# An LSTM step with i's weights stationary, and half of tanh(c) formed by ACT from g, i and f

## The chip, the cores and the metric
One core of one Trainium2 chip runs the kernel. The metric is the device time of one execution in microseconds (us). TensorE is written PE, VectorE DVE, ScalarE ACT, GpSimd POOL, SyncE SP; PEld is TensorE's weight load.

## The reference, cut to what matters
Two recurrent layers with residuals over x of shape (2, 1024, 256): an LSTM, and a layer of spiking neurons on its sum with x.

```python
def step(carry, xw_t):                  # LSTM, 1024 times, 2 rows of 256
    prev_h, prev_c = carry
    a = xw_t + prev_h @ Wh              # xw = x @ Wx + b, Wh 256 x 1024
    i, f, o = sigmoid of a's first three quarters; g = tanh(a[:, 3 * Hdim:])
    next_c = f * prev_c + i * g
    next_h = o * jnp.tanh(next_c)
x = x + lstm(x)
def step(carry, wx_t):                  # spikes, 1024 times
    ut = a * (ut - st) + (1.0 - a) * (wx_t + st @ Vz)
    st = (ut - 1.0 > 0)
x = x + spikes(x)
```

Nothing of step t + 1 of the LSTM can start before h of step t. The spiking layer runs some five steps behind the LSTM, between its operations.

## The kernel before, in words
Everything is kept by unit: partition p and a half k (0 or 1) name one of the 256 units, and the free dimension holds k and the batch b, so that h, c and the gates are tiles of 128 x 4. Sigmoid is made from tanh: h_pad holds twice h, c_half half of c, and the factors 0.5 are put into scales and biases.

Time goes in chunks of STEPS = 4 steps, s = 0 to 3. Semaphores count by TICK = 2 a step and CHUNK = 8 a chunk. Each engine has its own queue in program order; the order is written by hand, and semaphores tie the queues together.

- PE, `pe_lstm`: adds h @ Wh to what already stands in the PSUM banks for this chunk. f and i come from `product`, in which h is the stationary operand and the weights move: the result has the batch rows on partitions, so each needs a turn (a transpose of 32 x 32 blocks by DVE) to come to units. g and o come from `product_unit`, in which the weights are stationary and h's two columns move: no turn. A matmul of f32 makes two records in the trace, so `product` has 16 and `product_unit` 32. Then `pe_rec` (spikes @ V) and `pe_next` (a part of x @ Wx for the next chunk), `pe_y` at s = 0.
- DVE, `dve_scan`: turn of f (L365), turn of i (L367), the forget product (tanh f + 1) * c_half (L389), two scans (L395), one for each half, that multiply and add in three steps a lane: 2c = (tanh i + 1) * g + forget. Then `dve_h` (L411): h = (tanh o + 1) * tanh c, one for each half, and `dve_rest`/`dve_spike`: turn of rec (L333), `dve_c` (L415), spikes (L356), u (L358). In steps 1, 2 and 3 a turn of wy, g_next or o_next stands in `dve_h` ahead of h.
- ACT, `act_chunk`: tanh of f (L468), tanh of i and g in one activation (L472), tanh of o (L478), and two tanh of c (L482), one for each half. In step 3 it copies f_next into the f bank (L476) between L472 and L478, and after the step i_next, g_next and o_next into theirs (L485, L489, L492). Those copies are what the next chunk's products add to: f_next and so on hold x @ Wx + b. i_next and f_next are taken out of PSUM by ACT (L460, L465), g_next and o_next by DVE's turns; POOL adds the biases (L541, L546).
- POOL, `pool_chunk`, runs in its chunk's order: y_new, x, decay and left of the spiking layer, out, and the biases. `left` of slot 2 (L518) waits for `scan_parts` of step 3, that is for its tanh of i and g and its forget product; the bias of o_next stands behind it in the queue.
- PE's second half of the f product waits for h of half 1, the first only for half 0:

```python
for k, signal in enumerate((h0_ready, h1_ready)):
    pe.wait_ge(signal, t + 1)
    last = product(f_ps, ROWS, lambda k: h_left(slot, k, at), wh_sb, False, F, halves=(k,))
```

Of the kernel before, what the change touches and what calls it, by code (L numbers as in the profile page):

```python
# [12 lines left out]
C = 32  # L13
# [20 lines left out]
WARM_UPS, WARM_SEEDS, WARM_TAIL, WARM_COLS = 14, 2, 2, 512  # L34
# [15 lines left out]
BIAS_FI, BIAS_GO, COND, ALPHA = 0, 2 * HB, 2 * HB + 2 * HALVES, 2 * HB + 2 * HALVES + KB  # L50
ALPHA_ROW, SMALL = ALPHA + HALVES, ALPHA + HALVES + HID

def build(nc, x, small, wx, wh, wt, v, eye, noteye, out):
    with ExitStack() as ctx:  # L54
# [42 lines left out]
        c_half = sb("c_half", [128, KB])  # L97
        to = sb("to", [128, KB])


        scan_in = sb("scan_in", [128, 2, HALVES + 1, BATCH, 3])
        scan_line = scan_in[:, :, :, :, :].rearrange("p n k b s -> p (n k b s)")
        add_line, mul_line = (scan_line[:, lo:lo + 3 * KB] for lo in (1, 3 * (KB + BATCH)))
        scan_add, scan_mul = (a.rearrange("p (m s) -> p m s", s=3) for a in (add_line, mul_line))
        ig_tanh = scan_in[:, :, 0:HALVES, :, 2]
# [3 lines left out]
        f_next = sb("f_next", [128, HB])  # L109
        i_next = sb("i_next", [128, HB])  # L110
        g_next = sb("g_next", [128, HALVES, C])
        o_next = sb("o_next", [128, HALVES, C])
# [15 lines left out]
        f_ps, i_ps, o_bank = bank("f_ps"), bank("i_ps"), bank("o_ps")  # L128


        pair_ps = ctx.enter_context(nc.psum_tensor("pair_ps", [128, 2, 512], F32))
        unit_ps, g_bank = pair_ps[:, 0], pair_ps[:, 1]
        it_ps, c_tanh = unit_ps[:, 0:HB], pair_ps[:, :, 2 * HB:2 * HB + BATCH]
        ig_ps = pair_ps[:, :, 0:HB].rearrange("p n (k r) -> p n k r", r=C)
        scan_flat = pair_ps[:, :, HB:HB + 3 * BATCH]
        scan = scan_flat.rearrange("p k (b s) -> p k b s", s=3)[:, :, :, 2]
        g_ps, o_ps = (b[:, 0:HALVES * C].rearrange("p (k r) -> p k r", r=C)[:, :, 0:ROWS] for b in (g_bank, o_bank))
# [50 lines left out]
        i_taken = sem("i_taken")  # L188
# [44 lines left out]

        def product_unit(ps, right, w, gate, cols, start=False):
            for m in range(HALVES):
                for k in range(HALVES):
                    for j in range(GROUPS):
                        lo = gate + 128 * m + C * j
                        last = nc.tensor.matmul(ps[C * j:C * (j + 1), m, cols], w[:, k, lo:lo + C], right(k),  # L239
                                                start=start and m == 0 and k == 0, stop=k == HALVES - 1,  # L240
                                                skip_group_check=True)
            return last

        def pe_first_seeds(pe):

            pe.wait_ge(x_doubled, CHUNK)
            product(f_ps, ROWS, lambda k: x_seed[:, k, :], wx_sb, True, F).then_inc(first_seeded, 1)
            product(i_ps, ROWS, lambda k: x_seed[:, k, :], wx_sb, True, I).then_inc(first_seeded, 1)
            product_unit(o_ps, lambda k: x_seed[:, k, :], wx_sb, O, slice(0, ROWS), True).then_inc(first_seeded, 1)
            pe.wait_ge(g_doubled, 1)  # L250
            product_unit(g_ps, lambda k: x_seed[:, k, :], wx_sb, G, slice(0, ROWS), True).then_inc(first_seeded, 1)

        def pe_x(ps, gate, halves=range(HALVES)):

# [51 lines left out]
        def pe_lstm(pe, t0, s):  # L306
# [31 lines left out]
        def dve_spike(dve, s, w0, ending, lstm=True):  # L338
# [13 lines left out]
            if lstm and slot != STEPS - 2:  # L352
                dve_c()
# [8 lines left out]
        def dve_scan(dve, s, w0, spiking):  # L362
# [3 lines left out]
            dve.wait_ge(i_summed, t + TICK)  # L366
            nc.vector.transpose(it_ps, i_ps[:, 0:HB]).then_inc(ig_parts, 1)  # L367
            w1 = w0 + 2 * CHUNK
            if s == 2 and not isinstance(w1, int):
                w1 = nc.snap(w1)  # L370

# [464 lines left out]
```

## Time and profile before

| what | value |
|---|---|
| median of 3 runs | 1921.17 us (1920.93 to 1922.2) |
| profiled execution, its own time | 1921.01 us |
| its span, first to last instruction | 1919.2 us |
| mean granted TensorE clock | 0.997 |
| busy: PE, PEld, DVE, ACT, POOL | 1792.3, 1610.1, 1747.4, 1042.6, 1043.5 us |
| LSTM steps | 1024 in 256 chunks of 4 |

How to read it: busy time is the union of instruction times on one engine. Times of instructions are given as start and length; "x16" stands for 16 instructions merged into one line, from the first's start to the last's end. What is given in brackets is the engine's idle time ahead of the line and what ended it. The ends of matmuls are modelled. PEclk is the granted clock as a share of full speed (2.4 GHz).

### The profile page before, as it was taken

The page shows a single profiled execution, that of the slowest core. Times are in us where ns is not written, and L with a number is a line of the kernel's source. Part 1 is how long each engine was busy: PE and PEld are TensorE (multiplying, and loading weights), DVE is VectorE, ACT ScalarE, POOL GpSimd, SP SyncE. Part 2 cuts the span into 40 slices and gives each one's busy share as a digit, 9 for nine tenths or more (in the row PEclk, how much of TensorE's full clock was granted, in tenths as well). Part 3 has the DMA queues.
Part 4 walks back from the last instruction along what each step waited for, and adds up shares of the span by engine and source line. Part 5 has one row for each costly group of instructions (what it writes and reads, how often), then busy time and mean ns, then how long its engine had stood idle before and what let it go on. Part 6 is the DMA issues. An engine that isn't in the chain of part 4 may idle for free. (4 is left out here: it accounts for less than half of the span.)

```text
span 1919.2 us, 317895 instructions
## 1 busy us (share of the span) xinstructions
PE 1792.3 (93%) x135384; PEld 1610.1 (84%) x135384; DVE 1747.4 (91%) x12058; ACT 1042.6 (54%) x6660; POOL 1043.5 (54%) x4881
## 2 busy tenths in 40 slices
PE   7999999999999999999999999999999999999998
PEld 6888888888888888888888888888888888888886
DVE  5999999999999999999999999999999999999997
ACT  3555555555555555555555555555555555555554
POOL 4555555555555555555555555555555555555554
PEclk8999999999999999999999999999999999999999
DMA  2000000000000000000000000000000000000000
GB/s 73 3 2 2 2 2 2 2 2 2 2 2 2 2 2 2 2 2 2 2 2 2 2 2 2 2 2 2 2 2 2 2 2 2 2 2 2 2 2 3
DMA packets 74895, 7.76 MB, mean 4 GB/s; under 512 B 73984, under 2 KB 74112, under 8 KB 74624
## 3 DMA queue, kind: packets, MB, share of 16 engines
q1 hardware_dynamic: 74736, 7.38, 2.8%
q10 hardware_dynamic: 144, 0.20, 0.0%
q8 instruction: 6, 0.10, 0.0%
q14 instruction: 9, 0.07, 0.0%
HBM read 5.45 MB, written 2.10 MB: 4 GB/s over the span
## 5 line engine op out<-in xcount | busy, mean ns | idle before, releaser
L229 PE MATMUL f_ps<-wh_sb,h_pad 128*8 128x64 f32 x16384 | 423.0, 220 | 111.7 <-DVE h_pad L411 95.0
L239 PE MATMUL o_ps<-h_pad,wh_sb 128*32 128x2 f32 x32768 | 483.0, 174 | 2.7 <-issue 2.7
L229 PEld LDWEIGHTS f_ps<-wh_sb,h_pad 128*8 128x8 f32 x16384 | 235.9, 88 | 277.0 <-DVE h_pad L411 244.6
L239 PE MATMUL pair_ps<-h_pad,wh_sb 128*32 128x2 f32 x32768 | 464.1, 173 | 0.5 <-ACT pair_ps L489 0.5
L468 ACT ACTIVATE tf<-rec_ps 128x4 f32<-128x4 f32 x1024 | 177.8, 174 | 499.6 <-DVE rec_ps L365 499.6
L229 PE MATMUL rec_ps<-v_sb,spikes 128*2 128x64 f32 x16464 | 418.0, 218 | 7.9 <-DVE spikes L356 4.3
L239 PEld LDWEIGHTS pair_ps<-h_pad,wh_sb 128*32 128x32 f32 x32768 | 420.4, 111 | 0.9 <-ACT pair_ps L489 0.7
L229 PE MATMUL i_ps<-wh_sb,h_pad 128*8 128x64 f32 x16384 | 417.8, 219 | 0.0
L239 PEld LDWEIGHTS o_ps<-h_pad,wh_sb 128*32 128x32 f32 x32768 | 397.4, 108 | 2.9 <-issue 2.9
L395 DVE TENSOR_TENSOR_SCAN pair_ps<-scan_in 128x6 f32<-128x6 f32 x2048 | 273.6, 179 | 56.5 <-ACT scan_in L472 0.9
L411 DVE SCALAR_TENSOR_TENSOR h_pad<-to,pair_ps 128x2 f32<-128x2 f32 x2048 | 255.1, 156 | 46.1 <-ACT pair_ps L482 12.8
L229 PEld LDWEIGHTS i_ps<-wh_sb,h_pad 128*8 128x8 f32 x16384 | 285.6, 90 | 0.0
L365 DVE STREAM_TRANSPOSE rec_ps<-f_ps 128x64 f32<-128x64 f32 x1024 | 271.8, 265 | 12.5 <-PE f_ps L229 6.0
L498 POOL TENSOR_TENSOR decay<-u,a_unit 128x4 f32<-128x4 f32 x1024 | 204.6, 200 | 129.1 <-DVE u L358 129.0
L367 DVE STREAM_TRANSPOSE pair_ps<-i_ps 128x64 f32<-128x64 f32 x1024 | 271.5, 265 | 0.5 <-PE i_ps L229 0.5
L482 ACT ACTIVATE pair_ps<-pair_ps 128x2 f32<-128x2 f32 x2048 | 256.6, 157 | 5.2 <-DVE pair_ps L395 0.3
L333 DVE STREAM_TRANSPOSE rec<-rec_ps 128x64 f32<-128x64 f32 x1024 | 249.4, 244 | 2.1 <-PE rec_ps L229 1.7
L229 PEld LDWEIGHTS rec_ps<-v_sb,spikes 128*2 128x2 f32 x16464 | 230.7, 83 | 10.3 <-DVE spikes L356 5.3
L518 POOL TENSOR_TENSOR left<-left_wy,decay 128x4 f32<-128x4 f32 x768 | 153.6, 200 | 151.1 <-ACT scan_in L472 80.2
L478 ACT ACTIVATE to<-o_ps 128x4 f32<-128x4 f32 x1024 | 177.9, 174 | 83.4 <-PE o_ps L239 3.6
L472 ACT ACTIVATE scan_in<-pair_ps 128x8 f32<-128x8 f32 x1024 | 186.0, 182 | 51.1 <-PE pair_ps L239 1.3
L263 PE MATMUL gi_ps<-wx_sb,x_seed 128*8 128x64 f32 x8192 | 209.9, 220 | 0.0
(87 smaller groups left out, 2499.1 us busy)
## 6 DMA issues: line engine op xcount, KB each, us to landing
x_load<-x SPq DMA_DIRECT2D x257, 8.0 KB, 1.6
out<-out_unit SPq DMA_DIRECT2D x256, 8.0 KB, 1.4
wx_sb<-wx SPq DMA_DIRECT2D x1, 1024.0 KB, 5.1
wh_sb<-wh SPq DMA_DIRECT2D x1, 1024.0 KB, 7.7
eye_sb<-eye SPq DMA_DIRECT2D x1, 256.0 KB, 3.8
v_raw<-v SPq DMA_DIRECT2D x1, 256.0 KB, 3.7
noteye_sb<-noteye SPq DMA_DIRECT2D x1, 256.0 KB, 4.3
wt_raw<-wt SPq DMA_DIRECT2D x1, 256.0 KB, 5.2
```

Source lines behind the costliest of these rows:

```text
L229: last = nc.tensor.matmul(ps[C * j:C * j + rows, 0:HB], left(k), w[:, k, lo:lo + HB], start=start and k == 0, stop=k == HALVES - 1, skip_g ...
L239: last = nc.tensor.matmul(ps[C * j:C * (j + 1), m, cols], w[:, k, lo:lo + C], right(k), start=start and m == 0 and k == 0, stop=k == HALVE ...
L263: last = nc.tensor.matmul(ps[C * j:C * j + ROWS, 0:HB], x_seed[:, k, :], cols, start=k == 0, stop=k == HALVES - 1, skip_group_check=True)
L333: return nc.vector.transpose(unit.rearrange("p k r -> p (k r)"), ps[:, 0:HALVES * C])
L365: nc.vector.transpose(ft_ps, f_ps[:, 0:HB]).then_inc(ft_ready, 1)
L367: nc.vector.transpose(it_ps, i_ps[:, 0:HB]).then_inc(ig_parts, 1)
L395: nc.vector.tensor_tensor_scan(scan_flat[:, k, :], mul_line[:, lanes], add_line[:, lanes], 0.0, ALU.mult, ALU.add).then_inc(signal, 1)
L411: nc.vector.scalar_tensor_tensor(out=h_of(s + 1, k), in0=gate_o[:, k, :], scalar=1.0, in1=c_tanh[:, k, :], op0=ALU.add, op1=ALU.mult).then ...
L472: nc.scalar.activation(ig_tanh, ig_ps[:, :, :, lo:hi], ACT.Tanh, scale=0.25).then_inc(scan_parts, 1)
L478: nc.scalar.activation(by_half(to[:, :]), o_ps[:, :, lo:hi], ACT.Tanh, scale=0.25).then_inc(h_parts, 1)
L482: nc.scalar.activation(c_tanh[:, k, :], scan[:, k, :], ACT.Tanh, scale=0.5).then_inc(signal, 1)
L498: nc.gpsimd.tensor_tensor(decay[:, :], u[:, :], a_unit[:, :], ALU.mult).then_inc(decay_ready, 1)
```

## The change
i is made as g and o are: `product_unit` with its weights stationary, its tanh (ti) by an ACT instruction of its own, ahead of the tanh of f, and no turn. DVE turns ti into (tanh i + 1) / 2 in a column of the scan's input; the forget product reads c_half from PSUM, where the new scan leaves it (a third step of each lane multiplies by 0.5), so `dve_c` goes. The tanh of c of half 0 no longer waits for the scan: ACT forms tanh(g * i + forget) with scale and bias taken from columns of SBUF, one value for each partition, so one activation for each of the two batch columns. The scan is one of 12 elements, and only half 1's tanh of c reads it. o is made by halves, half 0 into the f bank behind the turn of f (PE waits for `ft_ready`), its tanh ahead of the pair, half 1's tanh behind it. The f bank and half 0 of the o bank are refilled by one copy of 72 columns in step 3, between the pair and the tanh of o's half 1, which so waits for o_next's bias. The turns of wy, g_next and o_next move behind the turn of f; i_next is now made by a turn in step 2 ahead of h, and not by ACT. PE issues two 128x512 zero products at the end of step 3. On POOL the bias of i_next moves behind that of g_next.

```diff
@@ PE
             gate_set(i_set)
-            product(i_ps, ROWS, lambda k: h_left(slot, k, at), wh_sb, False, I).then_inc(i_summed, TICK)
+            product_unit(i_ps, lambda k: h_of(slot)[:, k, :], wh_sb, I, slice(at, at + BATCH)).then_inc(i_parts, 1)
             gate_set(g_set)
-            if s > 0:
-                pe.wait_ge(forget_parts, TICK * t + 1)
-            product_unit(g_ps, ...).then_inc(ig_parts, 1)
+            product_unit(g_ps, ...).then_inc(g_summed, TICK)
+            pe.wait_ge(ft_ready, t + 1)
+            product_half(o0_ps, 0, ...).then_inc(o_summed, 1)
             gate_set(o_set)
-            product_unit(o_ps, ...).then_inc(o_summed, TICK)
+            product_half(o1_ps, 1, ...).then_inc(o_summed, 1)
@@ pe_next
+            if s == 3:
+                pe.wait_ge(i_turned, w0 + 2 * CHUNK)
+                pe.wait_ge(g_turned, w0 + 2 * CHUNK)
+                pe_zeros(gi_ps, WARM_LAST)
@@ DVE
-            dve.wait_ge(i_summed, t + TICK)
-            nc.vector.transpose(it_ps, i_ps[:, 0:HB]).then_inc(ig_parts, 1)
...
+            dve.wait_ge(i_parts, t + TICK)
+            nc.vector.tensor_scalar(scan_mul[:, :, 1], ti[:, :], 0.5, 0.5, ALU.mult, ALU.add).then_inc(forget_parts, 1)
+            dve.wait_ge(forget_parts, t + TICK)
+            nc.vector.scalar_tensor_tensor(out=scan_add[:, :, 1], in0=tf[:, :], scalar=1.0, in1=c_half,
+                                           op0=ALU.add, op1=ALU.mult).then_inc(lane_parts, 1)
+            dve.wait_ge(lane_parts, t + TICK)
+            nc.vector.tensor_tensor_scan(scan, ...).then_inc(c_ready, 1)
@@ ACT
+                act.wait_ge(i_parts, TICK * t + 1)
+                nc.scalar.activation(by_half(ti[:, :]), i_ps[:, :, lo:hi], ACT.Tanh, scale=0.25).then_inc(i_parts, 1)
                 act.wait_ge(ft_ready, t + 1)
                 nc.scalar.activation(by_half(tf[:, :]), batch_rows(ft_ps),
                                      ACT.Tanh, scale=0.25).then_inc(forget_parts, 1)
-                act.wait_ge(ig_parts, TICK * (t + 1))
-                nc.scalar.activation(ig_tanh, ig_ps[:, :, :, lo:hi], ACT.Tanh, scale=0.25).then_inc(scan_parts, 1)
+                act.wait_ge(g_summed, TICK * (t + 1))
+                nc.scalar.activation(by_half(scan_add[:, :, 0]), g_ps[:, :, lo:hi],
+                                     ACT.Tanh, scale=0.25).then_inc(lane_parts, 1)
+                act.wait_ge(o_summed, TICK * t + 1)
+                nc.scalar.activation(to[:, 0:BATCH], o0_ps[:, lo:hi], ACT.Tanh, scale=0.25).then_inc(h0_parts, 1)
+                act.wait_ge(lane_parts, TICK * (t + 1))
+                for b in range(BATCH):
+                    lane = nc.scalar.activation(c_tanh[0][:, b:b + 1], scan_add[:, b, 0:1], ACT.Tanh,
+                                                scale=scan_mul[:, b, 1:2], bias=scan_add[:, b, 1:2])
+                lane.then_inc(h0_parts, 1)
                 if s == STEPS - 1:
                     act.wait_ge(f_next_ready, w0 + CHUNK)
-                    nc.scalar.activation(f_ps[:, 0:HB], f_next[:, :], ACT.Copy).then_inc(f_set, CHUNK)
+                    act.wait_ge(h0_parts, w0 + CHUNK - 1)
+                    act.wait_ge(o_next_ready, w0 + CHUNK)
+                    nc.scalar.activation(f_ps[:, 0:HB + ROWS], fo_next[:, 0:HB + ROWS], ACT.Copy).then_inc(f_set, CHUNK)
                 act.wait_ge(o_summed, TICK * (t + 1))
-                nc.scalar.activation(by_half(to[:, :]), o_ps[:, :, lo:hi], ...).then_inc(h_parts, 1)
-                for k, (ready, count, signal) in enumerate(...):
-                    act.wait_ge(ready, count)
-                    nc.scalar.activation(c_tanh[:, k, :], scan[:, k, :], ACT.Tanh, scale=0.5).then_inc(signal, 1)
+                nc.scalar.activation(to[:, BATCH:KB], o1_ps[:, lo:hi], ACT.Tanh, scale=0.25).then_inc(h1_parts, 1)
+                act.wait_ge(c_ready, t + 1)
+                nc.scalar.activation(c_tanh[1], scan_c[:, BATCH:KB, 1], ACT.Tanh).then_inc(h1_parts, 1)
```

## Rows read from the trace of the kernel before

**Rows 1.** The page's busy shares; source view of the tanh of f, ns min/median/max.
```profile
PE 1792.3 (93%) x135384; PEld 1610.1 (84%) x135384; DVE 1747.4 (91%) x12058; ACT 1042.6 (54%) x6660; POOL 1043.5 (54%) x4881
...
L468 ACT ACTIVATE tf<-rec_ps x1024: 156/174/175, 10.6 to 1907.6; 128x4 f32<-128x4 f32 x171
```
**Rows 2.** Timeline of one step, s = 2: start us, length us, engine, line.
```profile
1005.20 0.41 PE L229 MATMUL f_ps<-wh_sb,h_pad 128*8 128x64 f32 x16
...
1005.43 0.41 PE L229 MATMUL i_ps<-wh_sb,h_pad 128*8 128x64 f32 x16
...
1005.65 0.44 PE L239 MATMUL pair_ps<-h_pad,wh_sb 128*32 128x2 f32 x31
1005.68 0.27 DVE L365 STREAM_TRANSPOSE rec_ps<-f_ps 128x64 f32<-128x64 f32 x1
...
1005.90 0.27 DVE L367 STREAM_TRANSPOSE pair_ps<-i_ps 128x64 f32<-128x64 f32 x1
...
1005.94 0.45 PE L239 MATMUL o_ps<-h_pad,wh_sb 128*32 128x2 f32 x31
1005.98 0.17 ACT L468 ACTIVATE tf<-rec_ps 128x4 f32<-128x4 f32 x1 [0.41 <-DVE rec_ps L365]
...
1006.20 0.18 ACT L472 ACTIVATE scan_in<-pair_ps 128x8 f32<-128x8 f32 x1
1006.21 0.17 DVE L389 SCALAR_TENSOR_TENSOR scan_in<-tf,c_half 128x4 f32<-128x4 f32 x1
...
1006.41 0.27 DVE L395 TENSOR_TENSOR_SCAN pair_ps<-scan_in 128x6 f32<-128x6 f32 x2
...
1006.48 0.17 ACT L478 ACTIVATE to<-o_ps 128x4 f32<-128x4 f32 x1
...
1006.62 0.25 ACT L482 ACTIVATE pair_ps<-pair_ps 128x2 f32<-128x2 f32 x2
1006.81 0.25 DVE L411 SCALAR_TENSOR_TENSOR h_pad<-to,pair_ps 128x2 f32<-128x2 f32 x2
...
1007.02 0.41 PE L229 MATMUL f_ps<-wh_sb,h_pad 128*8 128x64 f32 x16
```
**Rows 3.** Timeline of step 3 of a chunk: ACT's refills of the banks, POOL.
```profile
1000.72 0.18 ACT L472 ACTIVATE scan_in<-pair_ps 128x8 f32<-128x8 f32 x1
...
1000.79 0.22 ACT L476 ACTIVATE f_ps<-f_next 128x64 f32<-128x64 f32 x1
...
1000.98 0.20 POOL L518 TENSOR_TENSOR left<-left_wy,decay 128x4 f32<-128x4 f32 x1 [0.19 <-ACT scan_in L472]
...
1001.49 0.22 POOL L546 TENSOR_TENSOR o_next<-o_next,bias_go 128x16 f32<-128x16 f32 x1 [0.32 <-DVE o_next L333]
...
1001.75 0.19 ACT L489 ACTIVATE pair_ps<-g_next 128x16 f32<-128x16 f32 x1 [0.20 <-DVE c_half L415]
...
1001.91 0.19 ACT L492 ACTIVATE o_ps<-o_next 128x16 f32<-128x16 f32 x1
```
**Rows 4.** Timeline of POOL, two operations back to back.
```profile
1005.09 0.20 POOL L509 TENSOR_TENSOR left<-rest,wy 128x4 f32<-128x4 f32 x1 [0.17 <-DVE wy L333]
1005.24 0.22 POOL L511 TENSOR_TENSOR left_wy<-threshold,wy 128x16 f32<-128x16 f32 x1
```
**Rows 5.** Groups by line and form: busy us, mean ns, idle before.
```profile
L415 DVE TENSOR_SCALAR c_half<-pair_ps 128x4 f32<-128x4 f32 x1024 | 133.9, 131 | 0.0
...
L691 ACT ACTIVATE wx_sb<-wx_sb 128x512 f32<-128x512 f32 x1 | 0.6, 629 | 3.6 <-DMA wx_sb<-wx 3.6
...
L687 ACT ACTIVATE tf<-idle_bf 128x4 f32<-128x4 bf16 x1 | 0.2, 205 | 0.0
```
**Rows 6.** Windows: busy of PE, PEld, DVE, ACT, POOL, granted clock, DMA share, GB/s.
```profile
26.00:28.00 2.00, 1.48 (x114) 1.30 (x110) 1.29 (x7) 0.79 (x5) 1.76 (x5) 0.88 0.00 0
28.00:30.00 2.00, 2.00 (x102) 1.89 (x96) 0.96 (x8) 0.49 (x4) 0.79 (x4) 0.50 0.05 8
```
**Rows 7.** Timeline of PE at the lower clock.
```profile
28.61 0.69 PE L229 MATMUL f_ps<-wh_sb,h_pad 128*8 128x64 f32 x16
```

More of the change, by code:

```diff
@@ L96, in build @@
         tf = sb("tf", [128, KB])
-        c_half = sb("c_half", [128, KB])
+        ti = sb("ti", [128, KB])
         to = sb("to", [128, KB])
[L101 to L110, printed above, removed]
+        scan_add = sb("scan_add", [128, KB, 3])
+        scan_mul = sb("scan_mul", [128, KB, 3])
+        fo_next = sb("fo_next", [128, HB + HALVES * C])
+        f_next, o_next = fo_next[:, 0:HB], fo_next[:, HB:].rearrange("p (k r) -> p k r", r=C)
+        i_next = sb("i_next", [128, HALVES, C])
         g_next = sb("g_next", [128, HALVES, C])
-        o_next = sb("o_next", [128, HALVES, C])
         y_new = sb("y_new", [128, HALVES, ROWS])
@@ L126, in build @@
         out_unit = sb("out_unit", [128, HALVES, ROWS])
[L128 to L137, printed above, removed]
+        f_ps, c_bank, o_bank, i_bank, g_bank = (bank(name) for name in ("f_ps", "c_ps", "o_ps", "i_ps", "g_ps"))
+        scan = c_bank[:, 0:3 * KB]
+        scan_c = scan.rearrange("p (m s) -> p m s", s=3)
+        c_half = scan_c[:, :, 2]
+        c_tanh = [b[:, 2 * HB:2 * HB + BATCH] for b in (i_bank, c_bank)]
+        i_ps, g_ps = (b[:, 0:HALVES * C].rearrange("p (k r) -> p k r", r=C)[:, :, 0:ROWS] for b in (i_bank, g_bank))
+        o0_ps, o1_ps = f_ps[:, HB:HB + ROWS], o_bank[:, 0:ROWS]
         rec_ps = bank("rec_ps")
@@ L232, in product, with product_half @@
             return last
-        def product_unit(ps, right, w, gate, cols, start=False):
[L235 to L242, printed above, removed]
+        def product_half(ps, m, right, w, gate, cols, start=False):
+            for k in range(HALVES):
+                for j in range(GROUPS):
+                    lo = gate + 128 * m + C * j
+                    last = nc.tensor.matmul(ps[C * j:C * (j + 1), cols], w[:, k, lo:lo + C], right(k),
+                                            start=start and k == 0, stop=k == HALVES - 1,
+                                            skip_group_check=True)
+            return last
+        def product_unit(ps, right, w, gate, cols, start=False):
+            product_half(ps[:, 0, :], 0, right, w, gate, cols, start)
+            return product_half(ps[:, 1, :], 1, right, w, gate, cols)
         def pe_first_seeds(pe):
@@ L400, in dve_h @@
             gate_o = by_half(to[:, :])
-            if spiking and s == 1:
-                turn_wy()
             if s == 2:
-                turn(g_next[:, :, :], g_seed).then_inc(g_turned, CHUNK)
-            if s == 3:
-                turn(o_next[:, :, :], o_seed).then_inc(o_turned, CHUNK)
-            for k, (parts, signal) in enumerate(((h_parts, h0_ready), (c1_parts, h1_ready))):
+                dve.wait_ge(i_multiplied, w0 + CHUNK)
+                dve.wait_ge(i_set, w0 + CHUNK)
+                turn(i_next[:, :, :], i_seed).then_inc(i_turned, CHUNK)
+            for k, (parts, signal) in enumerate(((h0_parts, h0_ready), (h1_parts, h1_ready))):
                 dve.wait_ge(parts, t + TICK)
-                nc.vector.scalar_tensor_tensor(out=h_of(s + 1, k), in0=gate_o[:, k, :], scalar=1.0, in1=c_tanh[:, k, :],
+                nc.vector.scalar_tensor_tensor(out=h_of(s + 1, k), in0=gate_o[:, k, :], scalar=1.0, in1=c_tanh[k],
                                                op0=ALU.add, op1=ALU.mult).then_inc(signal, 1)
-        def dve_c():
-            nc.vector.tensor_scalar(by_half(c_half[:, :]), scan, 0.5, None, ALU.mult).then_inc(forget_parts, 1)
         def dve_prepare(dve, s):
@@ L454, in batch_rows @@
                     return unit.rearrange("p (m r) -> p m r", r=C)[:, :, lo:hi]
-                if s == 2:
-                    act.wait_ge(i_set, w0 + CHUNK)
-                    act.wait_ge(i_multiplied, w0 + CHUNK)
-                    nc.scalar.activation(i_next[:, :], i_seed, ACT.Copy).then_inc(i_taken, CHUNK)
                 if s == 3:
@@ L489, in act_chunk @@
             nc.scalar.activation(g_ps, g_next[:, :, 0:ROWS], ACT.Copy).then_inc(g_set, CHUNK)
[L490 to L492 removed]
+            act.wait_ge(h1_parts, w0 + CHUNK)
+            nc.scalar.activation(o1_ps, o_next[:, 1, 0:ROWS], ACT.Copy).then_inc(o_set, CHUNK)
         def pool_decay(pool, v):
```

189 lines of the change are left out of this document (89 added, 100 removed).

## The prediction
> **What bounds the kernel now.** First the page's busy shares and the tanh of f, which runs once a step [rows 1]. No engine is full all the time, yet the 1024 steps come (1907.6 - 10.6) / 1023 = 1.854 us apart. So the time is that of a chain which goes round once a step. Then one step in order of time [rows 2]. From one f product (1005.20) to the next (1007.02) are 1.82 us. The other 0.03 us of the mean are start-up and small disturbances, and I leave them as they are. All times from here on are us after the start of an f product.
>
> The chain: f product 0 to 0.41; DVE's turn of f 0.48 to 0.75; its turn of i behind it 0.70 to 0.97; tanh of i and g in one activation 1.00 to 1.18; two scans, starting 1.21 and 1.30; two tanh of c, from 1.42 and 1.51; two h, from 1.61 and 1.70; next f at 1.82. Beside it tanh of f runs 0.78 to 0.95, and DVE's forget product 1.01 to 1.18. So both branches reach the scan together: taking out only the turn of i gains little unless the forget product comes earlier too.
>
> Handovers read there [rows 2]: PE to DVE 0.07, DVE to ACT 0.03, ACT to DVE 0.03, DVE to its own next instruction through a semaphore 0.03, PE to ACT 0.09 (o ends 1006.39, its tanh starts 1006.48), DVE to PE 0.05. The f product is 16 records in 0.23 us of issue (1005.20 to 1005.43), so its second half, which needs h of half 1, starts 0.11 after its first. What sets a step is therefore the later of "h0 + 0.11" and "h1". Today: h0 is done at 1.61 + 0.16 = 1.77, PE starts 1.82, second half at 1.93. I follow this point, the start of the second half, from 0.11 to 1.93: the step of 1.82.
>
> **The front of the step: +0.12 us.** The i product now has 32 records like g's. From g's row they take 0.44 + 0.01 (31 of them, then one) [rows 2]. It starts at 0.23 and ends at 0.68. ACT gets it 0.09 later: tanh of i 0.77 to 0.94. It stands ahead of the tanh of f in ACT's queue, so that one starts 0.07 to 0.09 behind it, at 0.85, where it starts at 0.78 today (0.07 is the interval of [rows 3], 1000.72 to 1000.79; 0.09 is that of the two tanh of c: 0.25 for a pair of 0.16 each). DVE's new tensor_scalar on i waits for ti: 0.97, and takes 0.13 like today's one for c_half [rows 5], to 1.10. The forget product waits for it through a semaphore: 1.13 to 1.30, against 1.18 today. So although the turn of i (0.27) is gone, a product that ends later, a PE-to-ACT handover and a second DVE operation in a row take its place. Bounds: +0.06 to +0.17 (each of the handover, the scalar operation and the forget product may be 0.02 shorter or longer).
>
> The DVE turns for the next chunk (wy, g, o; 0.24 each) move behind the turn of f. They start at 0.48 + 0.22 = 0.70 and end at 0.94, before ti is done at 0.94 + 0.03. They cost nothing as long as ti covers them. The turn of i_next (step 2) runs in front of h0, from some 0.1 behind the scan's start for 0.24, to about 1.67, and h0 waits longer than that. dve_c, 0.13, is gone. It lay behind h and gives nothing, since the turn of f starts 0.07 after PE's last record, that is, it waits for PE.
>
> **The back of the step: +0.31 us.** Today: end of forget product 1.18, second half 1.93, so 0.75. Afterwards, with the forget product done at 1.30, ACT starts the first one-column tanh at 1.33. These two differ from every activation in the trace: scale and bias are columns of SBUF, one value per partition, instead of constants. No row shows what that costs. Below nothing is excluded, as the same computation is done and more is read. Lower bound zero: 0.17 long, like the small tanh with one side in SBUF [rows 2] (0.205 with both there [rows 5]), next start 0.09 later. Upper bound: each operand costs as much as a whole small activation, 0.16 (four of them in the chain, 0.28 a step more than I take, 2690 us). I take one issue interval of ACT, 0.09, for each operand, since each is one more read of a column ahead of the work, and 0.09 is what ACT needs from start to start for such a small read with its work [rows 2]. The two operands are needed in both instructions. So start to start is 0.09 + 0.18 = 0.27 and one is 0.17 + 0.18 = 0.35 long. First 1.33 to 1.68, second 1.60 to 1.95; h0 1.98 to 2.14; PE 2.19, its second half by issue 2.30. Behind them in ACT's queue: tanh of o half 1 from 1.87 (o is long summed), tanh of c half 1 from 1.96 to 2.12 (the scan of 12 elements starts at 1.33 and takes at most the 0.27 of today's two, so 1.60), h1 2.15 to 2.31, PE 2.36. The later one counts: 2.36. That is 1.06 behind the forget product, 0.31 more than today.
>
> The Trainium skill, "ScalarE: Activation LUTs", section "What ACT_TABLE_LOAD costs", states that every [128,1] pointer operand adds about 93 ns to an ACTIVATE. No row here has such an operand, and the page's fixed part with constants, 186 ns plus 0.833 ns an element, gives 0.61 us for the 512-element copy, which took 0.63 [rows 5]. By the page the sum would come to what I have taken; without its 93 ns it would be that of the second rival.
>
> **Step 3 of each chunk: +0.16 us.** The copy of f_next and o_next into the f bank stood behind the i and g tanh and before o was summed, where ACT had time (1000.79 to 1001.00, [rows 3]). Now it stands between the pair and the tanh of o half 1. It waits for o_next with bias. That POOL makes behind `left`, which waits for the forget product of this very step: 1.30 + 0.08 (`left` at 1000.98, behind an ACT end at 1000.90) = 1.38; the next POOL operation 0.15 later [rows 4], 0.22 long: 1.75; to ACT some 0.05, as from DVE to PE: 1.80. ACT is free of the pair only at 1.87, so POOL is just hidden. The copy then holds ACT for 0.07 to 0.22; I take 0.16, the interval of the two refills of 16 columns at 1001.75 and 1001.91. All behind it is 0.16 later. Without the operands' price the cover is gone: ACT would be free at 1.51 and wait until 1.80, and this step would lose 0.29 + 0.16 = 0.45.
>
> **PE.** It waits for the turn of f (0.75 + 0.05) before o's first half: free after g at 0.77, so 0.80 to 0.94, and the second to 1.07; rec waits for the scalar operation, 1.15 to 1.38; the next chunk's products, up to 0.47 (32 records), end at 1.85. The next f starts at 2.19. The two 512-column zero products of step 3 fit too. PE's extra work is hidden.
>
> **The sum.** 1024 x (0.12 + 0.31) = 440, 256 x 0.16 = 41, together +481 us. Against the profiled execution's 1921.0 (its span is 1919.2; the median of the runs is 1921.2) that gives 2402; I say 2400. The front's bounds move it by -61 and +51, and 0.02 of the back by 20: 2320 to 2475.
>
> **Rivals.**
> *One price for both operands* (they are fetched together): interval 0.18. Second half at 2.36 - 0.18 = 2.18, so +0.25 a step. In step 3 POOL decides: 1.80 instead of 1.69, plus 0.16. 256 + 69: 2246 us. For it: nothing in the rows speaks of two reads. 0.13.
> *The operands are free.* First tanh 1.33, second 1.42, o 1.51, c half 1 from 1.60 (1.63 if the scan takes its whole 0.27) to 1.76; h1 1.79 to 1.95; PE 2.00: +0.07 a step, +0.45 in step 3: 72 + 115, 2108 us. Against it: what is read must come from somewhere. 0.13.
> *The clock.* PE's granted clock is 1 but for the start-up. There it fell to 0.50, its lower level of 1.2 GHz, behind a stretch in which PE was busy for 1.48 of 2.00 us [rows 6]. The new steps leave it idle from 1.6 or 1.85 to 2.19. In that state an f product takes 0.69 [rows 7] instead of 0.41, and it lies in the chain: at least 0.28 x 1024 = 287 us more, 2690 us, if the clock stays down. Against it: the start-up also has a longer gap ahead of that stretch. 0.07.
> *Faster.* The turn of i is what keeps the scan back, and the forget product no longer waits for it or for ti: done at 1.18 as today; operands free, ACT at 0.07. Then tanh at 1.21 and 1.28, o 1.35, c half 1 1.42 to 1.58, h1 1.77, PE 1.82: 0.11 less a step, -113, and in step 3 +41: 1849 us. It decides when the forget product ends by about 1.2; with step 3 waiting for POOL as worked out above (+115) it is 1923, no gain. Against it is the order in ACT's queue, ti before tf, and the two DVE operations in a row. 0.04.
>
> **Chances and range.** Likeliest case 0.61, one price 0.13, free 0.13, clock 0.07, faster 0.04, and 0.02 for a balance near nothing. 2090 to 2480 holds most of the first three, about 8 in 10. A measurement of this kernel can tell 0.2% (4 us) from no change. Faster 0.04, same 0.02, slower 0.94.
>
> **What the new profile would show.** The one-column activations 0.35 long and 0.27 apart (0.17 and 0.09 if free); the tanh of i at 0.77 and the forget product at 1.13 behind the f product; the tanh of c half 1 right behind the tanh of o half 1, and waiting for ACT's queue, not for the scan; f products 2.25 apart, 2.41 after step 3; in step 3 the copy of 72 columns between the pair and o, with POOL's o bias ending just before it. PE's wait ahead of f released by h of half 1. I am wrong if the pair is short, if the tanh of i comes before the f turn ends, or if the granted clock is not near 1.

## The result, and the profile after

| | median, us | lowest to highest | beside before, us | ratio, 95% interval |
|---|---|---|---|---|
| the change | 2504.84 (4 runs) | 2497.23 to 2505.71 | 1921.05 | 1.303, 1.3003 to 1.3056 |

The change makes the kernel 583.8 us slower. I had forecast 2400 us with a range up to 2480, so the size was 105 us short. The side was right, and so was the chain of the ordinary step. What put the time outside the range are two terms that the sum did not have: PE's clock, taken as near 1, and instructions that ACT has to fetch again in every round of its loop.

The page of the changed kernel comes first: span, busy shares, PE's clock in 40 slices, an instruction queue, and two groups of section 5 (busy us, mean ns | idle before, releaser).

```profile
span 2502.9 us, 351749 instructions
...
PE 2217.7 (89%) x152296; PEld 1875.6 (75%) x152296; DVE 1693.4 (68%) x10266; ACT 1564.5 (63%) x9476; POOL 1011.0 (40%) x4882
...
PEclk8999899999899999888999999999999988999889
...
q14 instruction: 165, 1.35, 0.2%
...
L471 ACT ACTIVATE i_ps<-scan_add,scan_mul 128x1 f32<-128x1 f32 x2048 | 644.1, 346 | 13.7 <-DVE scan_add L391 8.7
...
L388 DVE TENSOR_SCALAR scan_mul<-ti 128x4 f32<-128x4 f32 x1024 | 175.0, 171 | 163.1 <-ACT ti L459 109.2
```

Against [rows 1], ACT's busy share rises from 54 to 63%, but no engine is full: still a chain sets the step. There are two lines that I had not looked for. PE's clock has eights in it, and queue q14, which brings instructions, has 165 packets of 1.35 MB.

Next, one undisturbed step (s = 0) in order of time, from f product to f product; it answers to [rows 2].

```profile
1506.64 0.45 PE L224 MATMUL f_ps<-wh_sb,h_pad 128*8 128x64 f32 x16 [0.29 <-DVE h_pad L410]
...
1506.91 0.44 PE L234 MATMUL i_ps<-h_pad,wh_sb 128*32 128x2 f32 x31
...
1507.45 0.17 ACT L459 ACTIVATE ti<-i_ps 128x4 f32<-128x4 f32 x1 [0.90 <-PE i_ps L234]
...
1507.54 0.17 ACT L461 ACTIVATE tf<-rec_ps 128x4 f32<-128x4 f32 x1
...
1507.66 0.17 DVE L388 TENSOR_SCALAR scan_mul<-ti 128x4 f32<-128x4 f32 x1
...
1507.86 0.16 DVE L391 SCALAR_TENSOR_TENSOR scan_add<-tf,c_ps 128x4 f32<-128x4 f32 x1
...
1508.06 0.24 DVE L395 TENSOR_TENSOR_SCAN c_ps<-scan_mul,scan_add 128x12 f32<-128x12 f32 x1
1508.06 0.63 ACT L471 ACTIVATE i_ps<-scan_add,scan_mul 128x1 f32<-128x1 f32 x2
...
1508.63 0.15 ACT L481 ACTIVATE to<-o_ps 128x2 f32<-128x2 f32 x1
1508.68 0.16 ACT L484 ACTIVATE c_ps<-c_ps 128x2 f32<-128x2 f32 x1
1508.72 0.16 DVE L410 SCALAR_TENSOR_TENSOR h_pad<-to,i_ps 128x2 f32<-128x2 f32 x1 [0.42 <-ACT i_ps L471]
1508.87 0.16 DVE L410 SCALAR_TENSOR_TENSOR h_pad<-to,c_ps 128x2 f32<-128x2 f32 x1
1508.93 0.39 PE L224 MATMUL f_ps<-wh_sb,h_pad 128*8 128x64 f32 x11 [0.31 <-DVE h_pad L410]
```

The step is 2.29 us. Both columns of the pair take 0.63 together. The tanh of o half 1 and of c half 1 stand right behind it, though the scan (L395) had ended at 1508.30, almost 0.4 us before: it is ACT's queue that they wait for.

Over all 1024 steps the medians by s = 0, 1, 2, 3, taken from one tanh of f to the next, are 2.31, 2.29, 2.29, 2.43 us, a chunk of 9.32; before they are 1.86, 1.83, 1.83, 1.84, a chunk of 7.36. The difference over 256 chunks is 256 x 1.96 = 502 us. The other 82 us are not in the ordinary step. Once in 32 steps there is this, in the timeline of the changed kernel:

```profile
1560.57 0.16 ACT L492 ACTIVATE o_ps<-fo_next 128x8 f32<-128x8 f32 x1
...
1562.27 0.17 ACT L459 ACTIVATE ti<-i_ps 128x4 f32<-128x4 f32 x1 [1.54 <-issue]
...
1562.70 0.61 PE L224 MATMUL rec_ps<-v_sb,spikes 128*2 128x64 f32 x16 [0.95 <-DVE scan_mul L388]
...
1563.75 0.62 PE L224 MATMUL f_ps<-wh_sb,h_pad 128*8 128x64 f32 x16
```

"issue" says that ACT waited for nothing that the profile shows. The second half of the step's f product had started at 1560.60. In the undisturbed step the tanh of i came 0.66 us behind that point (1506.79 and 1507.45), so here it would have stood at 1561.26; it came 1.01 us late. ACT's loop has 8 chunks in its body, 32 steps, and this is the first activation of a new round. The trace has such a stall at each of the 31 starts of a round from the second on, 0.85 to 1.2 us over the step's median and 29 us in all. Behind the stall PE's products are longer (f 0.62 instead of 0.45), and the windows of 10 us show why. Columns: window, its length, busy us of PE, PEld, DVE, ACT, POOL (instructions), granted clock, DMA share, GB/s.

```profile
1550.00:1560.00 10.00, 8.97 (x616) 7.15 (x612) 6.93 (x42) 6.84 (x40) 4.29 (x21) 1.00 0.02 2
1560.00:1570.00 10.00, 8.78 (x523) 8.39 (x524) 5.74 (x36) 4.72 (x32) 3.03 (x15) 0.66 0.02 3
1570.00:1580.00 10.00, 8.93 (x673) 7.54 (x669) 7.20 (x44) 6.72 (x41) 4.42 (x21) 1.00 0.02 2
...
1640.00:1650.00 10.00, 9.71 (x578) 9.00 (x578) 6.54 (x40) 5.55 (x37) 3.67 (x18) 0.66 0.01 2
```

PE was idle for 0.95 us in the stalled step, and then part of the window runs at the lower level, 1.2 GHz: a mean of 0.66. The next such window, 1640 to 1650, follows the next stall. The 10 us behind each of the 31 stalls have a mean granted clock between 0.56 and 0.83.

### The profile page after: what moved, and what is told of

It is laid out like the page before. It is cut to its first block, busy times and chain, and to the rows that moved or that the text cites. A ratio compares the mean times of both kernels' runs of the same rounds, so it can differ in the third digit from the quotient of the medians.

```text
span 2502.9 us, 351749 instructions
## 1 busy us (share of the span) xinstructions
PE 2217.7 (89%) x152296; PEld 1875.6 (75%) x152296; DVE 1693.4 (68%) x10266; ACT 1564.5 (63%) x9476; POOL 1011.0 (40%) x4882
## 3 DMA queue, kind: packets, MB, share of 16 engines
q14 instruction: 165, 1.35, 0.2%
## 4 chain that ended last, share of the span: by engine, by line
PE 51%; ACT 31%; issue 10%; DVE 7%; DMA 0%; ACTq 0%; DVEq 0%; POOL 0%; SPq 0%; POOLq 0%
ACT i_ps L471 19%; PE f_ps L224 18%; PE g_ps L234 13%; PE i_ps L234 11%; DVE h_pad L410 6%; ACT scan_add L464 6%; ACT to L467 5%; PE rec_ps L224 3%; PE f_ps L234 2%; PE gi_ps L263 1%; PE yfo_ps L263 1%; PE o_ps L234 1%; DVE scan_add L391 1%; DVE scan_mul L388 0%; ACT ti L459 0%
## 5 line engine op out<-in xcount | busy, mean ns | idle before, releaser
L459 ACT ACTIVATE ti<-i_ps 128x4 f32<-128x4 f32 x1024 | 177.9, 174 | 798.4 <-PE i_ps L234 782.5
L471 ACT ACTIVATE i_ps<-scan_add,scan_mul 128x1 f32<-128x1 f32 x2048 | 644.1, 346 | 13.7 <-DVE scan_add L391 8.7
L234 PE MATMUL g_ps<-h_pad,wh_sb 128*32 128x2 f32 x32768 | 496.7, 176 | 1.5 <-issue 1.5
L234 PE MATMUL i_ps<-h_pad,wh_sb 128*32 128x2 f32 x32768 | 483.6, 175 | 1.2 <-issue 1.2
L234 PEld LDWEIGHTS i_ps<-h_pad,wh_sb 128*32 128x32 f32 x32768 | 453.3, 116 | 1.3 <-issue 1.3
L234 PEld LDWEIGHTS g_ps<-h_pad,wh_sb 128*32 128x32 f32 x32768 | 415.5, 112 | 1.6 <-issue 1.6
L234 PE MATMUL f_ps<-h_pad,wh_sb 128*32 128x2 f32 x16384 | 342.4, 178 | 1.6 <-issue 1.6
L388 DVE TENSOR_SCALAR scan_mul<-ti 128x4 f32<-128x4 f32 x1024 | 175.0, 171 | 163.1 <-ACT ti L459 109.2
L234 PEld LDWEIGHTS f_ps<-h_pad,wh_sb 128*32 128x32 f32 x16384 | 259.0, 113 | 1.7 <-issue 1.7
L395 DVE TENSOR_TENSOR_SCAN c_ps<-scan_mul,scan_add 128x12 f32<-128x12 f32 x1024 | 204.1, 199 | 40.0 <-ACT scan_add L464 1.8
```

What stands on the lines that cost most here:

```text
L234: last = nc.tensor.matmul(ps[C * j:C * (j + 1), cols], w[:, k, lo:lo + C], right(k), start=start and k == 0, stop=k == HALVES - 1, skip_gr ...
L388: nc.vector.tensor_scalar(scan_mul[:, :, 1], ti[:, :], 0.5, 0.5, ALU.mult, ALU.add).then_inc(forget_parts, 1)
L395: nc.vector.tensor_tensor_scan(scan, scan_mul[:, :, :].rearrange("p m s -> p (m s)"), scan_add[:, :, :].rearrange("p m s -> p (m s)"), 0.0 ...
L459: nc.scalar.activation(by_half(ti[:, :]), i_ps[:, :, lo:hi], ACT.Tanh, scale=0.25).then_inc(i_parts, 1)
L471: lane = nc.scalar.activation(c_tanh[0][:, b:b + 1], scan_add[:, b, 0:1], ACT.Tanh, scale=scan_mul[:, b, 1:2], bias=scan_add[:, b, 1:2])
```

## The experiments

All were run beside the kernel before, on the same chip as it; each ratio is to it. A "4" at the end of a name stands for a loop of 4 chunks on ACT instead of 8. Kernels with that edit are compared with one another. pair_const4, pair_bias4, pool_first4 and no_scalar4 leave out a part of the computation, as said with each, and serve to price it; they are no kernels to use.

### The size of ACT's loop: act4, before_act16

```diff
-DVE_CHUNKS, DVE_FIRST, ACT_CHUNKS = 7, 3, 8
+DVE_CHUNKS, DVE_FIRST, ACT_CHUNKS = 7, 3, 4      # act4, on the changed kernel
+DVE_CHUNKS, DVE_FIRST, ACT_CHUNKS = 7, 3, 16     # before_act16, on the kernel before
```

> The changed kernel with ACT's loop body of 4 chunks instead of 8, nothing else. Theory: the longer body of the changed kernel is fetched anew in each of ACT's 32 rounds; that is the stall of about 1 us in front of the tanh of i once in 32 steps, and the granted clock falls behind it only because PE stands still. Then both go: 29 us of stalls and some 50 us of slower steps less, about 2420 us, clock near 1, few packets in the instruction queue. Rival 1, the branch itself costs the time: 64 rounds instead of 32, about 2590 us. Rival 2, the clock falls from the idle time that every step now has: only the 29 us go, about 2475 us, clock still near 0.93.

> The kernel before with ACT's loop body of 16 chunks instead of 8, nothing else. Theory (a body that outgrows what ACT holds is fetched anew each round, about 1 us, and the clock falls behind each such stall): 16 rounds of 1.0 to 2.5 us, 1935 to 1960 us, over 100 packets in the instruction queue. Rival (the stall of the changed kernel has to do with its new waits or operands): no change, 1921 us.

act4: 2439.50 us (2435.54 to 2440.50), ratio 1.269 (1.2669 to 1.2711), 65 us less from a loop count alone. That is between my theory (about 2420 us, clock near 1) and rival 2 (about 2475 us): the clock rose from 0.935 to 0.978 only. before_act16: 1930.91 us (1930.27 to 1931.78), ratio 1.0051 (1.0034 to 1.0068). The instruction queue on the pages of before, act4 and before_act16, in this order:

```profile
q14 instruction: 9, 0.07, 0.0%
```
```profile
q14 instruction: 7, 0.06, 0.0%
```
```profile
q14 instruction: 118, 0.97, 0.2%
```

With a long body instructions are brought again and again, with a short one they are not, in both kernels. So the 165 packets of the changed kernel, some five for each of 32 rounds, belong to its ACT loop; ACT went from 6660 [rows 1] to 9476 instructions over the run. What a refetch costs differs. Here it is about 1 us of wait a round, 29 us in all, and the other 36 of the 65 us are left for the clock behind it. In the old kernel it is only 9.6 us over 16 rounds, some 0.6 us each, and the clock stayed at 0.995. My expectation there, 1935 us or more, was too high.

### The zero products and the clock: zero_last4, zero_three4

```diff
-                pe_zeros(gi_ps, WARM_LAST)      # zero_last4; zero_three4: WARM_LAST = 3 instead of 2
```

> act4 without the two 512-column zero products at the end of step 3. Theory (the clock fell in the changed kernel only behind ACT's stall, and idle time of the size of a normal step does no harm): as act4, about 2440 us, clock 0.97 to 0.98. Rival (the idle time of these steps is near what makes the clock fall, and the zero products hold it): clock at 0.9 or below, over 2500 us.

> The changed kernel with ACT's body of 4 chunks and three 512-column zero products in step 3 instead of two. Theory (what lies between 2439.5 us and the 1024 undisturbed steps, about 9.31 us a chunk, is the granted clock of 0.978, and PE's activity in these products holds it): the clock rises to 0.99 or more and the time falls to 2395 to 2425 us. Rival (the third product ends after h0 and so delays the next f product by up to 0.2 us a chunk, and the clock is as high as it will be): 2440 to 2490 us, clock 0.98.

zero_last4: 2596.13 us (2584.84 to 2659.36), ratio 1.3514 (1.3481 to 1.3547), mean granted clock 0.796 in the profiled execution of 2584.84 us. Its four executions differ much: three took 2584.84 to 2601.17 us, the fourth 2659.36 at a clock of 0.674. zero_three4: 2424.97 us (2423.86 to 2426.72), ratio 1.2624 (1.2603 to 1.2645), clock 0.99. act4 between them has two products, 0.978. The clock in 40 slices of zero_last4, act4 and zero_three4:

```profile
PEclk6777888887888677777787888787888888878677
```
```profile
PEclk7999999999999999999999999999999999999998
```
```profile
PEclk8999999999999999999999999999999999999998
```

My theory for zero_last4 fell: the ordinary idle time of the new steps does bring the clock down, and the two products that the change adds are what holds it. Taking them out costs 157 us by the medians (152 with the fourth execution left aside), a third one gives 14.5 back, and in the trace of zero_three4 step 3 stays at its 2.43 us, so the third one too is hidden behind the pair. At 2425 us the kernel is 504 us above before: the 502 us of the ordinary steps. So 583.8 = 504 + 14.5 for the clock that two products don't hold + 65 for the stalls and the clock behind them. The three terms add up by construction, as each is the difference of two of the runs; what bears the account out is that the 504 agree with the 502 read from the steps.

### The price of a column operand: pair_const4, pair_bias4, scan_both4

```diff
                 lane = nc.scalar.activation(c_tanh[0][:, b:b + 1], scan_add[:, b, 0:1], ACT.Tanh,
-                                            scale=scan_mul[:, b, 1:2], bias=scan_add[:, b, 1:2])
+                                            scale=1.0)                               # pair_const4
+                                            scale=1.0, bias=scan_add[:, b, 1:2])     # pair_bias4
@@ scan_both4: in place of the pair
+                act.wait_ge(c_ready, t + 1)
+                nc.scalar.activation(c_tanh[0], scan_c[:, 0:BATCH, 1], ACT.Tanh).then_inc(h0_parts, 1)
```

> As act4, and the two one-column activations take a constant scale and no bias, so half 0 of tanh of c is not formed from i and f; queues, waits and counts stay. Theory (each of the two column operands costs about 0.09 us in length and in interval): the pair is 0.17 long and 0.09 apart, 0.38 a step less, then the scan or the queue decides; step 3 waits for POOL's bias of o_next: steps of 1.90 and once 2.35, about 2110 us. Rival (a one-column activation from SBUF into PSUM is slow by itself): like act4, about 2420 us.

> As act4, and the two one-column activations take their bias from a column but a constant scale, so half 0 is formed without i. Theory (every operand its own price): 0.26 long, 0.18 apart, 0.19 a step less than act4, in step 3 less, since POOL decides there: about 2270 us. Rival (one price for both operands together): like act4, about 2420 us.

> As act4, but half 0's tanh of c is one activation of two columns that waits for the scan, as half 1's does; everything else of the change stays. Theory (the pair is the cost of the back of the step, the front and step 3 the rest): steps of about 2.01, step 3 waits for POOL, 2.33: about 2190 us, still far above 1921. Rival (the pair is the whole cost): about 1920 us.

| kernel | us (range) | ratio (95%) | clock | one of the pair, ns | regular step, step 3 |
|---|---|---|---|---|---|
| act4, two columns | 2439.50 (2435.54 to 2440.50) | 1.269 (1.2669 to 1.2711) | 0.978 | 346 | 2.29, 2.43 |
| pair_bias4, one | 2299.44 (2292.77 to 2301.28) | 1.1948 (1.1928 to 1.1968) | 0.970 | 255 | 2.11, 2.42 |
| pair_const4, none | 2158.08 (2154.97 to 2165.42) | 1.1237 (1.1216 to 1.1258) | 0.984 | 165 | 1.93, 2.42 |
| scan_both4, no pair | 2248.33 (2244.36 to 2253.67) | 1.1695 (1.1672 to 1.1717) | 0.981 | | 2.04, 2.42 |

The group of L471 on the pages of pair_const4 and of pair_bias4:

```profile
L471 ACT ACTIVATE i_ps<-scan_add 128x1 f32<-128x1 f32 x2048 | 271.8, 165 | 5.9 <-DVE scan_add L391 2.5
```
```profile
L471 ACT ACTIVATE i_ps<-scan_add 128x1 f32<-128x1 f32 x2048 | 457.5, 255 | 6.1 <-DVE scan_add L391 2.7
```

165, 255, 346 ns: each column operand adds 0.09 us to each activation, and as much to the interval. The busy sums say the same: 0.27, 0.45 and 0.63 us a step for the pair. The regular step loses 0.18 us with the first operand taken out and 0.18 with the second. This is the price that I took. The Trainium skill, "ScalarE: Activation LUTs", section "What ACT_TABLE_LOAD costs", gives about 93 ns for each such operand; the traces agree, with 90 and 91 ns. And scan_both4 shows what going round the scan is worth: the plain way, half 0's tanh of c from the scan as well, is 191 us faster than the pair that was to be early. The pair starts as early as the scan, but the scan takes 0.20 us of DVE and the pair 0.63 of ACT. All three times are above what I had expected: 2158 us for 2110 (pair_const4), 2299 for 2270 (pair_bias4) and 2248 for 2190 (scan_both4). For pair_const4 and scan_both4, where I had given steps, most of that is in the steps: 1.93 and 2.42 for 1.90 and 2.35, and 2.04 (2.08 at s = 1) and 2.42 for 2.01 and 2.33. Why they are that much longer is not shown.

### POOL's place in step 3: pool_first4

```diff
@@ on pair_const4
-            pool_left(pool, 2, t0 - STEPS + 2, more)
             if more:
                 pool_unit_bias(pool, o_next, 2, o_turned, o_next_ready, t0)
+            pool_left(pool, 2, t0 - STEPS + 2, more)
```

> pair_const4 (constant operands, ACT's body of 4 chunks) with POOL's bias of o_next ahead of `left` in its queue instead of behind it. Theory (without the price of the operands, step 3 waits for that bias, which waits for the forget product): step 3 goes from 2.42 to about 2.10, 256 x 0.32 = 82 us less than pair_const4, about 2076 us. Rival (the copy of 72 columns is what step 3 pays for): no change, about 2158 us.

2060.76 us (2059.49 to 2061.29), ratio 1.0725 (1.0707 to 1.0743): 97 us less than pair_const4, where I had expected 82. Step 3 of pair_const4 and then of pool_first4, in their timelines:

```profile
1301.55 0.27 ACT L471 ACTIVATE i_ps<-scan_add 128x1 f32<-128x1 f32 x2
1301.60 0.20 POOL L518 TENSOR_TENSOR left<-left_wy,decay 128x4 f32<-128x4 f32 x1 [0.30 <-DVE scan_add L391]
1301.75 0.22 POOL L546 TENSOR_TENSOR fo_next<-fo_next,bias_unit 128x16 f32<-128x16 f32 x1
1302.08 0.23 ACT L479 ACTIVATE f_ps<-fo_next 128x72 f32<-128x72 f32 x1 [0.26 <-POOL fo_next L546]
```
```profile
1300.05 0.21 POOL L546 TENSOR_TENSOR fo_next<-fo_next,bias_unit 128x16 f32<-128x16 f32 x1
1300.19 0.27 ACT L471 ACTIVATE i_ps<-scan_add 128x1 f32<-128x1 f32 x2
1300.23 0.20 POOL L518 TENSOR_TENSOR left<-left_wy,decay 128x4 f32<-128x4 f32 x1
1300.39 0.22 ACT L479 ACTIVATE f_ps<-fo_next 128x72 f32<-128x72 f32 x1
```

With a short pair ACT waits for the bias that stands behind `left`. With the bias first, step 3 falls from 2.42 to 2.09 us, 84 us over 256 chunks; the rest of the 97 is not in the medians, and the clock, 0.993 instead of 0.984, may be its cause. The 0.16 that remain above the regular 1.93 are the copy's: it starts 0.20 behind the pair and waits for nothing. In the changed kernel this wait is hidden under the long pair: there the bias was in at 1503.75 and the copy began at 1503.90.

### DVE's operation on i: no_scalar4

```diff
@@ on scan_both4
-            nc.vector.tensor_scalar(scan_mul[:, :, 1], ti[:, :], 0.5, 0.5, ALU.mult, ALU.add).then_inc(forget_parts, 1)
...
@@ ACT writes tanh i into the scan's column itself
-                nc.scalar.activation(by_half(ti[:, :]), i_ps[:, :, lo:hi], ACT.Tanh, scale=0.25).then_inc(i_parts, 1)
+                nc.scalar.activation(by_half(scan_mul[:, :, 1]), i_ps[:, :, lo:hi], ACT.Tanh, scale=0.25).then_inc(forget_parts, 1)
```

> scan_both4 without DVE's tensor_scalar on i: ACT writes the tanh of i straight into the scan's column, so i's factor is tanh i and not (tanh i + 1) / 2. Theory (that operation and its two handovers keep the forget product back, and so the scan; PE's g product is next): the scan 0.09 earlier, 92 us less than scan_both4, about 2155 us. Rival (the scan waits for g or for the tanh of f anyway): no change, about 2248 us.

2120.76 us (2119.91 to 2120.76), ratio 1.1038 (1.102 to 1.1056): 127.6 us below scan_both4, more than the 92 that I expected. The regular step is 1.93 us, step 3 2.32. Some 0.11 us a step is the operation and its handover, 112 us over the run by the medians; the clock, 0.993 instead of 0.981, may be the cause of the rest.

### What is left of the idea: mend4, mend_bare4

i with stationary weights and no turn, but none of the parts priced above. tanh i goes into the scan as an addend (four elements a lane: 1, 1 + tanh i, g times that plus forget, half of it), so that DVE has one operation less in front of the scan than before.

```diff
@@ mend4, on no_scalar4 with pool_first4's order
-                nc.scalar.activation(by_half(scan_mul[:, :, 1]), i_ps[:, :, lo:hi], ACT.Tanh, scale=0.25).then_inc(forget_parts, 1)
+                nc.scalar.activation(by_half(scan_add[:, :, 1]), i_ps[:, :, lo:hi], ACT.Tanh, scale=0.25).then_inc(forget_parts, 1)
...
+                nc.scalar.activation(by_half(scan_mul[:, :, 2]), g_ps[:, :, lo:hi],
+                                     ACT.Tanh, scale=0.25).then_inc(lane_parts, 1)
...
+                act.wait_ge(c_ready, t + 1)
+                nc.scalar.activation(c_tanh[0], scan_c[:, 0:BATCH, 2], ACT.Tanh, scale=0.5).then_inc(h0_parts, 1)
+                act.wait_ge(c_ready, t + 1)
+                nc.scalar.activation(c_tanh[1], scan_c[:, BATCH:KB, 2], ACT.Tanh, scale=0.5).then_inc(h1_parts, 1)
                 if s == STEPS - 1:     # the copy of 72 columns behind both
@@ mend_bare4, on mend4
-                pe_zeros(gi_ps, WARM_LAST)
```

> The changed kernel without what the earlier runs priced: no operand columns, no scalar operation of DVE on i, POOL's o bias ahead of left, the copy behind the last tanh of c, ACT's body 4 chunks. A lane of the scan now has four elements (1; 1 + tanh i; g times that plus forget, which is 2c; half of it), all the reference's values. Both halves' tanh of c come from the one scan, in ACT's order tanh of i, f, g, o half 0, o half 1, c half 0, c half 1. Theory (what then remains is the i product with its 32 records, whose end moves g's back by some 0.04, and the one scan that serves both halves): steps of 1.86 to 1.92 us, 1935 to 1990 us, no faster than before. Rival (the turn of i, dve_c and the scalar operation being gone from DVE, the chain is now shorter than the old one): steps below 1.80 us, under 1900 us.

> mend4 without the two zero products of step 3. In mend4 the f product after step 3 starts 0.33 us behind h of half 0 instead of 0.21, and PE is busy for 97% of the span. Theory (in the shorter steps the zero products are no longer hidden: they end behind h0 and hold the f product; the copy of 72 columns allows it some 0.04 us earlier): step 3 falls from 2.03 to 1.97 to 2.01 us, and as PE is busy enough without them the clock stays at 0.98 or more: 2010 to 2030 us. Rival (what the zero products do for the clock they do here too): the clock falls below 0.95 and the time rises above 2060 us.

mend4: 2030.93 us (2030.41 to 2031.38), ratio 1.057 (1.0552 to 1.0587), clock 0.992; medians by s 1.94, 1.91, 1.91, 2.03. mend_bare4: 2070.20 us (2064.86 to 2074.77), ratio 1.0783 (1.0765 to 1.0801), clock 0.962. Steps 1 and 2 are where the theory put them (1.86 to 1.92); the time is 41 us above it, from step 3 (0.12 over them, 31 us) and step 0 (0.03, 8 us). The timeline of mend_bare4 shows what waits there:

```profile
1301.95 0.23 ACT L478 ACTIVATE f_ps<-fo_next 128x72 f32<-128x72 f32 x1
1301.98 0.16 DVE L407 SCALAR_TENSOR_TENSOR h_pad<-to,i_ps 128x2 f32<-128x2 f32 x1 [0.22 <-ACT i_ps L470]
...
1302.32 0.41 PE L224 MATMUL f_ps<-wh_sb,h_pad 128*8 128x64 f32 x16 [0.51 <-ACT f_ps L478]
```

Behind the last tanh of c the copy ends after h, and PE waits for the copy: by h of half 0 (1302.14) and the handover of 0.05 it would have started 0.13 us earlier. So there is no free place left for it in ACT's queue. I had taken the zero products for the cause; without them step 3 is 2.03 us all the same, and only the clock falls. The time is over 2060 us, though PE is busy for 92% of the span. That is the rival's side, though the clocks of the four executions, 0.953 to 0.962, stay above its 0.95.

Why even this is slower than before, in a regular step (f product at 1302.19 in mend4's trace, next at 1304.10):

```profile
1302.96 0.18 ACT L457 ACTIVATE scan_add<-i_ps 128x4 f32<-128x4 f32 x1 [0.95 <-PE i_ps L234]
...
1303.04 0.17 ACT L459 ACTIVATE tf<-rec_ps 128x4 f32<-128x4 f32 x1
...
1303.24 0.16 DVE L389 SCALAR_TENSOR_TENSOR scan_add<-tf,c_ps 128x4 f32<-128x4 f32 x1 [0.18 <-ACT tf L459]
1303.26 0.18 ACT L462 ACTIVATE scan_mul<-g_ps 128x4 f32<-128x4 f32 x1
...
1303.47 0.20 DVE L393 TENSOR_TENSOR_SCAN c_ps<-scan_mul,scan_add 128x16 f32<-128x16 f32 x1
...
1303.70 0.16 ACT L471 ACTIVATE i_ps<-c_ps 128x2 f32<-128x2 f32 x1
```

The forget product starts 1.05 behind the f product, against 1.01 in [rows 2]; the tanh of g 1.07, against 1.00 for i and g in one; the scan 1.28 against 1.21. The i product's 32 records put g's end later, and with it the tanh of g. The tanh of f starts at 0.85 instead of 0.78, 0.08 behind the tanh of i that now stands ahead of it in ACT's queue, and with it the forget product is late. The old turn of i arrived together with the rest, and what stands in its place arrives later, so taking it out gives nothing. I did not try i and g in one activation in this form, nor the tanh of f ahead of that of i. So it is shown that these forms are slower than before, not that every form with i's weights stationary is.

## Why the prediction came out as it did

- **The bound**, a chain round f, tanh, scan and h once a step: right. With the stall and most of the clock's loss gone, 504 us of loss are 502 by the step medians.
- **The front, +0.12.** Taken from the start of the f product's second half (0.11 in the prediction, 1506.79 in the step above), the tanh of i was to come at 0.66 and did; the scalar operation 0.86, came 0.87; the forget product 1.02, came 1.07; the pair 1.22, came 1.27. The term that was mis-sized is the scalar operation: 0.17 us, not the 0.13 borrowed from [rows 5]. The trace of the changed kernel tells why. DVE had been idle before it, if only for some ns, 985 of 1024 times, and then it took 0.17 us or more; 36 of the 39 times that it stood directly behind another operation it took 0.13 or 0.14, as here:

```profile
228.63 0.25 DVE L339 STREAM_TRANSPOSE fo_next<-yfo_ps 128x64 f32<-128x64 f32 x1
...
228.81 0.13 DVE L388 TENSOR_SCALAR scan_mul<-ti 128x4 f32<-128x4 f32 x1
```

  The row that I borrowed has 0.0 of idle time before it: `dve_c` always ran behind another operation. The new one waits for ti. The bound of 0.02 that I gave it was too narrow.
- **The back, +0.31.** From start to start 0.29 and then 0.28 for 0.27, length 0.346 for 0.35, tanh of c half 1 directly behind that of o half 1. As forecast the later point is h of half 1: in the step above it ends at 1509.03, and the second half of the next f product starts at 1509.08. Two f products are 2.29 apart where I had 2.25, and these 0.04 are the front's. The back is right, and with it the rivals "one price" and "the operands are free" are out: pair_bias4 and pair_const4 show each operand paid by itself.
- **Step 3, +0.16.** Measured 0.14 above the regular step. The remark that POOL's bias was just hidden and would decide if the operands were cheap is what pair_const4 and pool_first4 show: 0.49 more in step 3 of pair_const4, where I had worked out 0.45.
- **PE, "extra work is hidden".** True of the zero products and misleading: I asked what they cost and not what they are for. In act4 they carry 157 us by holding the clock (zero_last4).
- **"Granted clock near 1".** This step failed. The sum gives the clock nothing, and I had it only as a rival of 0.07 with a clock that stays down, 2690 us. What happened lies between: 0.935 over the span, down for a few steps behind each stall and at times elsewhere. zero_last4, 0.796 and 2596 us, comes nearest to what the rival described.
- **What the prediction did not have at all** is the size of ACT's loop body. The change gives ACT about 11 more instructions a chunk, and the body of 8 chunks is brought anew each round. act4 puts that at 65 us: 29 of waits and 36 of the clock behind them. Nothing on the page of before pointed there; its q14 line, with 9 packets, got its meaning only by before_act16. Whether 8 chunks still fit after the change no row could tell.

In sum: 481 us were forecast for the ordinary steps and 504 measured. The scalar operation's 0.04 a step would be 41 us by itself; against it stand step 3 (0.14 for 0.16) and the steps of before, whose medians are 1.83 to 1.86 us and not the 1.82 of the row, so part of the error is balanced by luck. The clock is 14.5 us and the loop 65. These last two, 80 us, are the terms that the sum had at nothing, and they put the time 25 us above the range; without them it would have been 2425 us, inside it.

## What to carry to other kernels

When one thing is taken out of a chain, find out first which branch arrives last: here the turn of i came together with the forget product, and what replaced it came later than both. Per-partition scale and bias on ScalarE cost 0.09 us each, more than half a small activation, so they are no way round an operation on another engine that takes 0.2. After any edit that adds instructions to an unrolled loop compare the packets of the instruction queues. When the steps of a kernel get longer look at PE's granted clock in windows: its idle time can cost more than its length, and filling it with products of zeros can pay, 157 us here.

## What the runs showed of the hardware that I had not expected

- In both kernels the instructions of the longer loop body are fetched in every round, those of the shorter are not: 165 instruction packets with ACT's 8 chunks of the changed kernel, 7 with 4; 118 with 16 chunks of the kernel before, 9 with 8. The wait is about 1 us a round in the one, and in the other the time is some 0.6 us a round longer.
- The clock of before was 0.997 with PE busy for 93% of the span; the changed kernel with a short loop has 0.796, 0.978 and 0.99 with none, two and three products of zeros in a chunk.
- One and the same 128x4 scalar operation of DVE, L388, took 0.17 us where the engine had been idle before it and 0.13 directly behind another operation (36 of 39 times in the changed kernel, 39 of 39 in scan_both4). Whether the idle time or the wait for another engine's result makes it longer is not shown: here the two come together.
